# Gathering plain node rows for two of every eight edge tiles while the wide tables are written, in a four-layer graph network

### What does this kernel compute?

```python
# first layer: a weight for each edge type
msg = sum over r of (h[src] * (etypes == r)[:, None]) @ weight[r]
x = x + segment_sum(msg, dst)
# second layer: plain mean of h[src]; third: an edge MLP on h[src], h[dst], edge_attr
# fourth layer: attention
q         = h[dst] @ Wq + bq
key_base  = h[src] @ Wk1 + W_r.mean(-1)[edge_type] @ Wk2 + bk
scores    = (q . key_base)[:, None] + q @ (rule_emb[rule_ids] @ Wk3).T
mean_attn = mean over rules of segment_softmax(scores / 8, dst)
msg       = h[src] @ W_r[edge_type]
x = x + relu(layernorm(segment_sum(msg * mean_attn, dst) + bias))
```

### Which lines change?

With WHOLE = (12, 16), tiles 6 and 7 of each of the first 12 groups of L0 and of the first 16 groups of L3 are no longer taken from the wide table. A plain table of `h` is stored first, and Pool gathers 24 and 32 tiles of 64-value rows from it before it waits for the wide table. In the loop over the groups, each pair of tiles is transposed (TensorE), copied (ScalarE), multiplied by all types' weights (TensorE), masked by type and summed over types (VectorE) into its two places of the ring; in L3 the key half is made by two further matmuls and a copy. L3's clearing of the sums moves behind its first chunk.

```diff
+        WHOLE = (12, 16)
...
+        def ahead_of(l, k):
+            return 2 if l in (0, 3) and k < WHOLE[l // 3] else 0
+        def fetched(l, k):
+            return tiles_in(k) - ahead_of(l, k) - (picks_of(k) if l == 1 else 0)
...
 # SyncE
+            plain_table(h[:], table1_d, "h", 1)
             tables_out(0, table0_d)
...
+            plain_table(h[:], table1_d, "h", 7)
             tables_out(1, table3_d)
...
 # GpSimd
+            def gather_ahead(l, rows_):
+                for i in range(2 * WHOLE[l // 3]):
+                    t = i // 2 * SG + SG - 2 + i % 2
+                    nc.gpsimd.indirect_dma_start(rows_[:, i, :], None, table1_d[:, :],
+                                                 bass.IndirectOffsetOnAxis(ap=tile_idx1[:, t:t + 1], axis=0)).then_inc(s("ahead_in"), 16)
+            pool.wait_ge(s("first_sources"), 1)
+            pool.wait_ge(s("plain_table_out"), 32)
+            gather_ahead(0, ahead0)
             pool.wait_ge(s("tables_made"), 1)
...
-                for t in range(k * SG, k * SG + tiles_in(k) - (picks_of(k) if l == 1 else 0)):
+                for t in range(k * SG, k * SG + fetched(l, k)):
...
+            pool.wait_ge(s("plain_table_out"), 128)
+            gather_ahead(3, ahead3)
             for b in range(4):
                 pool.wait_ge(tab[b], 32 * len(range(b, NT, 4)))
...
 # VectorE, L0 (of_type3 in L3 is alike: 2 products of 512 and a sum of 1024)
+            def of_type0(k):
+                place = (k * SG + SG - 2) % PLACES
+                dve.wait_ge(s("ahead_done"), k)
+                for half in range(2):
+                    dve.wait_ge(s("ahead_mm"), 2 * k + half + 1)
+                    for q in range(2):
+                        V.tensor_tensor(sides[:, q, R0 // 2 * half:R0 // 2 * (half + 1), :], room[2 * half + q].rearrange("p (r d) -> p r d", d=D),
+                                        type0[:, 2 * k + q, R0 // 2 * half:R0 // 2 * (half + 1)].unsqueeze(2).broadcast_to([P, R0 // 2, D]),
+                                        ALU.mult).then_inc(s("ahead_read"), 1)
+                dve.wait_ge(s("ahead_read"), 4 * k + 5)
+                if k >= TRING:
+                    dve.wait_ge(s("used"), k - TRING + 3 + 3)
+                V.tensor_reduce(got0[:, place:place + 2, 0:D], sides.rearrange("p q r d -> p q d r"), AX, ALU.add).then_inc(s("ahead_done"), 1)
             def first_layer():
+                of_type0(0)
                 for g in range(G):
                     dve.wait_ge(s("used"), g + 1)
                     onehots(g, g % 2)
+                    if g + 1 < WHOLE[0]:
+                        of_type0(g + 1)
...
 # TensorE, L0
+            def turned0(k):
+                pe.wait_ge(s("ahead_read"), 1 if k == 0 else 4 * k - 2)
+                T.transpose(room[0][:, 0:P], ahead0[:, 2 * k:2 * k + 2, :].rearrange("p t d -> p (t d)"), ident[:]).then_inc(s("ahead_T"), 1)
+            def typed0(k):
+                pe.wait_ge(s("ahead_sb"), k + 1)
+                for half in range(2):
+                    if k:
+                        pe.wait_ge(s("ahead_read"), 4 * k - 1 + 2 * half)
+                    for q in range(2):
+                        hf = slice(q * D, (q + 1) * D)
+                        last = T.matmul(room[2 * half + q], aheadT0[hf, k % 2, :], w0[hf].rearrange("p r d -> p (r d)")[:, 512 * half:512 * half + 512],
+                                        start=True, stop=True)
+                    last.then_inc(s("ahead_mm"), 1)
...
+                    if l == 0 and g + 1 < WHOLE[0]:
+                        typed0(g + 1)
+                    if l == 0:
+                        pe.wait_ge(s("ahead_done"), min(g + 1, WHOLE[0]))
...
 # TensorE, L3
+            def typed3(k):
...
+                for q in range(2):
+                    hf = slice(q * D, (q + 1) * D)
+                    T.matmul(acc[:, 512 * q:512 * q + 512], aheadT3[hf, k % 2, :], wr3[hf].rearrange("p r d -> p (r d)"), start=True, stop=True)
+                T.matmul(acc[:, 1024:1024 + P], aheadT3[:, k % 2, :], wk1_both, start=True, stop=False, skip_group_check=True)
+                last = T.matmul(acc[:, 1024:1024 + P], typeT[:, k // 8, :], rel_rows[:, 2 * (k % 8):2 * (k % 8) + 2, :].rearrange("p q d -> p (q d)"),
+                                start=False, stop=True, skip_group_check=True)
...
                     query(g, b, n)
+                    if g + 1 < WHOLE[1]:
+                        typed3(g + 1)
+                    if g + 2 < WHOLE[1]:
+                        turned3(g + 2)
...
-            clear_sums()
             for c in range(SC):
                 chunk(pe, c, step3(c))
+                if c == 0:
+                    pe.wait_ge(s("ahead_read"), 81)
+                    pe.wait_ge(s("ahead_keys"), WHOLE[1])
+                    clear_sums()
                 mix(c)
```

More of the change, by code:

```diff
@@ L96, in network @@
         PLACES = 64
+        WHOLE = (12, 16)
+        QR0 = D + NR
         got = early(P, [PLACES * W])
@@ L198, in network @@
         rule_e = sb("rule_e", [P, P, NR])
+        assert SG * WHOLE[0] <= P and 2 * WHOLE[0] * D <= NT * QR0 and 2 * WHOLE[0] * (R0 + 1) <= P * NR
+        ahead0 = qn_room[:, 0:2 * WHOLE[0] * D].rearrange("p (t d) -> p t d", d=D)
+        type0 = rule_e.rearrange("p s r -> p (s r)")[:, 0:2 * WHOLE[0] * R0].rearrange("p (t r) -> p t r", r=R0)
+        type0_i = rule_e.rearrange("p s r -> p (s r)")[:, 2 * WHOLE[0] * R0:2 * WHOLE[0] * (R0 + 1)].bitcast(i32).rearrange("p (k q) -> p k q", q=2)
+        sides = ohT.rearrange("p b j k -> p (b j k)").rearrange("p (q r d) -> p q r d", q=2, d=D)
+        aheadT0 = msg.rearrange("p b j d -> p (b j d)")[:, 0:2 * P].rearrange("p (b k) -> p b k", b=2)
+        assert 2 * R0 * D == 2 * SG * P
         pack = early(P, [SC, 4, P], i32)
@@ L237, in network @@
         prob_m = uvT[:, P * NR:2 * P * NR].rearrange("p (s r) -> p s r", r=NR)
+        assert WHOLE[1] <= PIECES[0] and 2 * WHOLE[1] <= 2 * P // R3 and 2 * P * NR + 2 * WHOLE[1] * D <= 2 * C
+        ahead3 = uvT[:, 2 * P * NR:2 * P * NR + 2 * WHOLE[1] * D].rearrange("p (t d) -> p t d", d=D)
+        oh_room = oh.rearrange("p b j k -> p (b j k)")
+        typeT = oh_room[:, 0:2 * P].rearrange("p (c k) -> p c k", c=2)
+        sides3 = oh_room[:, 256:256 + 2 * R3 * D].rearrange("p (q r d) -> p q r d", q=2, d=D)
+        type3_room = oh_room[:, 1280:1280 + 2 * P]
+        type3 = type3_room[:, 0:2 * WHOLE[1] * R3].rearrange("p (t r) -> p t r", r=R3)
+        aheadT3 = oh_room[:, 1536:1536 + 2 * P].rearrange("p (b k) -> p b k", b=2)
+        type3_i = oh_room[:, 1792:1792 + 2 * WHOLE[1]].bitcast(i32).rearrange("p (k q) -> p k q", q=2)
+        sel = oh_room[:, 1824:1832]
+        of_eight = oh_room[:, 1840:1856]
+        rel_one = oh_room[:, 1856:1856 + D]
+        h_room = h.rearrange("p t d -> p (t d)")
+        rel_rows = h_room[:, 0:16 * D].rearrange("p (c d) -> p c d", d=D)
+        wk1_both = h_room[:, 16 * D:16 * D + P]
+        assert R3 * 16 == P
         RING3 = 2 * P * W
+        got3 = flat[:, RING3:RING3 + PLACES * 2 * D].rearrange("p (t d) -> p t d", d=2 * D)
         assert RING3 + PLACES * 2 * D <= SLOTS * (D - 3) and 2 * P * NR <= C
@@ L330, in picks_of @@
             return PICK if k % 2 and 1 <= k // 2 <= PICKS else 0
+        def ahead_of(l, k):
+            return 2 if l in (0, 3) and k < WHOLE[l // 3] else 0
+        def fetched(l, k):
+            return tiles_in(k) - ahead_of(l, k) - (picks_of(k) if l == 1 else 0)
         def tiles_landed(eng, l, k):
             b = k % TRING
[L336 to L340, removed]
+            of_layers = sum(fetched(n, q) for n in range(l) for q in range(b, TG, TRING))
+            eng.wait_ge(tile_gat[b], 16 * (of_layers + sum(fetched(l, q) for q in range(b, k + 1, TRING))))
         EARLY = 6
@@ L417, in _ @@
             for j, name in enumerate(("src", "edge_type_16", "edge_type_8")):
-                sp.dma_start(tile_pack[:, j, 0:SC - 1, :], a[name][0:(SC - 1) * P * P].rearrange("(c p k) -> p c k", p=P, k=P)).then_inc(s("tiles_in"), 16)
+                sp.dma_start(tile_pack[:, j, 0:SC - 1, :], a[name][0:(SC - 1) * P * P].rearrange("(c p k) -> p c k", p=P, k=P)).then_inc(s("tiles_in" if j else "sources_in"), 16)
                 sp.dma_start(tile_pack[0:TE - 1 - (SC - 1) * P, j, SC - 1, :],
@@ L439, in tables_out, with plain_table @@
                     table_out(l, n, n % 4, table)
+            def plain_table(src_, table, signal, count):
+                for k, (t0, t1) in enumerate(HALVES):
+                    sp.wait_ge(s(signal), count + k)
+                    sp.dma_start(table[t0 * P:t1 * P, :].rearrange("(t p) d -> p t d", p=P), part(src_, t0, t1)).then_inc(s("plain_table_out"), 16)
+            plain_table(h[:], table1_d, "h", 1)
             tables_out(0, table0_d)
@@ L458, in _ @@
                 sp.dma_start(ea_slot_d[START[c]:START[c] + ROWS_OF[c], :], ea_rows[0:ROWS_OF[c], :]).then_inc(s("ea_slot_out"), 16)
[L460 to L463, removed]
```

(119 more changed lines are left out.)

### Where does the old version spend its time?

The page is one execution under the profiler, slowest core; times in us unless marked ns, Lnnn a source line. Parts: engine busy times, 40 slices in busy tenths (PEclk is TensorE's granted clock), DMA queues, the critical chain, the costliest instruction groups (busy, mean ns, idle before and its releaser), DMA issues.

```text
span 2204.9 us, 28258 instructions
## 1 busy us (share of the span) xinstructions
PE 1467.5 (67%) x8188; PEld 1345.5 (61%) x8188; DVE 1010.2 (46%) x3405; ACT 477.7 (22%) x1108; POOL 1442.7 (65%) x1509
## 2 busy tenths in 40 slices
PE   7343333333569999986898889988583337657773
PEld 3243333333469999986887888888553327646773
DVE  6221111111388888855333333333442235555587
ACT  4100000000069888712101010011221111111120
POOL 2577777777377777762777777775027777777750
PEclk9655555555578898867555555555666556656686
DMA  7623131313111221212333333332073223323220
GB/s 257 217 44 102 26 102 27 83 27 73 27 34 42 47 47 43 46 22 50 65 67 63 70 62 70 62 67 53 1 281 81 77 75 81 80 71 81 72 68 15
DMA packets 153147, 158.63 MB, mean 72 GB/s; under 512 B 101641, under 2 KB 105273, under 8 KB 152028
## 3 DMA queue, kind: packets, MB, share of 16 engines
q0 software_dynamic: 48352, 69.47, 14.1%
q1 hardware_dynamic: 104652, 87.36, 13.8%
HBM read 119.76 MB, written 44.36 MB: 74 GB/s over the span
## 4 chain that ended last, share of the span: by engine, by line
POOL 56%; issue 19%; PE 12%; DVE 7%; DMA 4%; ACT 1%; SPq 1%; DVEq 0%; POOLq 0%; ACTq 0%
POOL flat L539 56%; PE ps L1231 4%; PE ps L1249 3%; DMA table<-flat 2%; PE ps L1206 1%; DVE oh L732 1%; PE ps L1443 1%; PE ps L1181 1%; DMA flat<-table,flat 1%; DVE flat L753 1%; PE ps L1190 1%; PE ps L1218 1%; DVE var L619 0%; ACT flat L1081 0%; DVE uvT L612 0%
## 5 line engine op out<-in xcount | busy, mean ns | idle before, releaser
L539 POOL DMA_INDIRECT flat<-table,flat x1085 | 1044.5, 963 | 442.3 <-issue 328.5
L1249 PE MATMUL ps<-flat,oh 128*128 x1664 | 322.9, 375 | 341.4 <-DMA flat<-table,flat 323.0
L732 DVE TENSOR_SCALAR oh<-iota_n,drel 128x128 f32<-128x128 f32 x1248 | 265.3, 302 | 617.1 <-PE ps L1249 427.0
L539 POOL DMA_INDIRECT flat<-table,tile_idx x391 | 379.1, 969 | 225.2 <-issue 118.5
L1249 PEld LDWEIGHTS ps<-flat,oh 128*128 128x128 f32 x1664 | 307.1, 286 | 356.6 <-issue 355.1
L1391 PE MATMUL ps<-qn,ohT 128*128 x832 | 170.2, 389 | 103.6 <-DVE ohT L738 101.1
L1231 PE MATMUL ps<-uvT,flat 128*128 128x192 bf16 x2200 | 218.6, 269 | 15.5 <-ACT flat L1085 15.2
L1218 PE MATMUL ps<-msg,oh 128*128 128x64 f32 x832 | 186.9, 418 | 59.4 <-ACT msg L1103 59.4
L1391 PEld LDWEIGHTS ps<-qn,ohT 128*128 128x128 f32 x832 | 159.4, 295 | 109.7 <-issue 109.5
L1231 PEld LDWEIGHTS ps<-uvT,flat 128*128 128x128 bf16 x2200 | 212.3, 109 | 21.1 <-issue 15.8
L1218 PEld LDWEIGHTS ps<-msg,oh 128*128 128x128 f32 x832 | 177.7, 325 | 68.1 <-issue 68.0
(11 more groups left out here) (282 smaller groups left out, 1218.1 us busy)
## 6 DMA issues: line engine op xcount, KB each, us to landing
table<-flat SPq DMA_DIRECT2D x52, 512.0 KB, 4.4
drow<-slot_node SPq DMA_DIRECT2D x104, 256.0 KB, 3.5
flat<-table,flat POOLq DMA_INDIRECT x1085, 2.5
flat<-edge_attr_by_slot SPq DMA_DIRECT2D x52, 128.0 KB, 3.8
flat<-table,tile_idx POOLq DMA_INDIRECT x391, 2.6
edge_attr_padded<-edge_attr SPq DMA_DIRECT2D x1, 6250.0 KB
flat<-tile_source SPq DMA_DIRECT2D x22, 256.0 KB, 3.2
edge_attr_by_slot<-flat SPq DMA_DIRECT2D x2, 2048.0 KB, 6.8
```

Source lines behind the costliest of these rows:

```text
L539: nc.gpsimd.indirect_dma_start(dest(t % PLACES), None, table, at_).then_inc(tile_gat[k % TRING], 16)
L732: last = V.tensor_scalar(oh[:, b, j, :], iota_n[:], drel[:, bass.ds(g * SG + j, 1)], None, ALU.is_equal)
L1249: last = T.matmul(acc[:, bass.ds(n[j] * pitch + shift, width)], oh[:, b % 2, j, :], got[:, bass.ds(place[j], width)], start=False, stop=Tr ...
```

### What were the times without the change?

| what | before |
|---|---|
| time, median of 3 runs | 2211.79 us (2205.06 to 2216.82) |
| the profiled execution: its own time, its span | 2206.75 us, 2204.9 us |
| busy in the span: PE, DVE, ACT, POOL | 1467.5, 1010.2, 477.7, 1442.7 us |
| chain that ended last: POOL gathers (L539) | 56% of the span, and "issue" 19% |
| gathers at L539: L0 to L2 (index tile in `flat`), and L3 (`tile_idx3`) | 1085 and 391 |
| first and last of the L3 gathers issued | 1637.1 and 2134.0 us |
| first gather of L0 issued | 66.9 us |
| indirect (software) DMA queue | 48352 packets, 69.47 MB, 14.1% of 16 engines' span |
| DMA busy share while the L0 table is written (20 to 60 us) | 0.84, at 325 GB/s |
| granted TensorE clock, 20 to 60 us and 100 to 350 us | 1.00 and 0.50 |

### What happened to the run time?

The kernel now needs 2.9% less time.

| | before | after |
|---|---|---|
| time, median of 4 runs each | 2208.43 us | 2144.12 us |
| ratio of after to before | | 0.9708, 95% interval 0.9671 to 0.9744 |
| the profiled execution: its span | 2204.9 us | 2140.8 us |
| gathers from the wide tables in L0 and L3 | 391 and 391 | 367 and 359 |
| first wide gather of L0 issued; first and last of L3 | 66.9; 1637.1 and 2134.0 us | 69.3; 1610.3 and 2066.5 us |

Line 583 is the gather line (539 of before), 571 the gathers made ahead; the new work is at 1454 (matmuls with all types), 802 (products by type) and 808 (sum over types) in L0, and at 1570, 1019 and 1025 in L3. First the source view of the two gather lines: count, duration in ns (least, median, most), first and last start.

What follows compares the result with a forecast made beforehand. Pool's issue of gathers was taken to bound the first and last layers. From 2212 us, 70 us of gathers (30 and 40) leave and 12 us (5 and 7) of DMA sharing return: 2153 us, range 2138 to 2182.

Steps and rivals of the forecast that it cites:

- Pool's issue of indirect gathers: First and last layers: Pool's issue bounds both, 1.25 and 1.26 us a gather; moving 24 and 32 saves 30 and 40 us.
- the last layer's gathers would just fit ahead of its table: Last layer: 32 gathers, 40 us, can start once the plain table is stored, some 40 us before the wide one completes.
- What was given back: Table writes of first and last layers: moved gathers share the DMA engines, 0.21 us each, charged 5 and 7 us.
- VectorE's work: First layer, per group: one-hots, products and sum together 7.6 us, to fit under Pool's six remaining gathers, 7.5 us.
- The sum of 2048 values: First layer, VectorE, per group: the sum takes about 2.4 us.
- Eight one-hots: First layer, VectorE, per group: eight one-hots take 2.4 us.
- four products: First layer, VectorE, per group: four products of 512 take 2.8 us.
- The ring: First layer's 12 groups: Pool can go four or five groups ahead, so at most a few us are lost.
- The bad case: Both layers, half clock: serial steps, some 17 and 14 us a group against 10.2; ends near 2283 us; slower 0.04.
- 2212: Whole kernel: the time before the change, in us, from which the forecast subtracts 70 and adds 12.

### Why was the prediction right in its time, and where a term was off?

**What bounded the kernel.** The prediction took Pool's issue of indirect gathers, about 1.25 us each, as the bound of the first and last layers. That was right and is the main cause of the outcome: 24 and 32 gathers left the path, 24 x 1.25 and 32 x 1.26, together 70 us. In the traces the stretch from the first to the last issue of a wide gather fell from 494.0 to 463.6 us in the first layer and from 496.9 to 456.2 us in the last: 30.4 and 40.7 us. That the last layer's gathers would just fit ahead of its table was right too: the last of them ended at 1607.2 us, and Pool waited another 3.0 us for the table. When Pool issued the same number of wide gathers again, with all the new work kept, the kernel took 2215.04 us, 0.4% more than before. With the first layer changed alone it saved 28.7 us, with the last alone 34.0 us.

**What was given back.** The prediction charged 12 us for gathers that share the DMA engines with the table write, from the mean engine time of a gather over the whole launch. This term was mis-sized. In the first layer the gathers and not the table set the start: the table's last block landed at 67.8 us against 66.1 before, the last gather made ahead ended at 69.0 us, and the first wide gather came 2.4 us later than before, because the 24 gathers, from 38.4 us on, are a little longer than Pool's gap. It need not come out so. With the first layer alone changed the block landed at 70.8 us, and the first wide gather followed at 71.6, so there the table came last. With the last layer alone changed, where only the store of the plain table is added ahead of the first layer's wide table, the block landed at 67.3 us; so not all of the delay is the gathers'. In the last layer the write took 3 to 4 us more (38.7 us against 35.6; with the last layer alone changed 40.0). Its rate hardly moved (377 GB/s to 372), so what the gathers cost was not far from their bytes: 32 x 32 KB at 372 GB/s is 2.8 us, where the charge for this layer was 7. The page "DMA: Bandwidth & Descriptors" of the Trainium skill, section "Queues, rings and completion order", says that a DMA engine takes turns between the queues that have work, a packet at a time. The trace agrees as far as it can show it: both went on through the stretch, at a summed 372 GB/s with the DMA engines 0.97 busy.

**VectorE's work.** The prediction put a group of the first layer at 7.6 us on VectorE. The total came out, 7.6 us wherever VectorE did not wait, but by luck, as its terms were off both ways. The sum of 2048 values was put at 2.4 us and took 3.62. Eight one-hots, put at 2.4 us, took 1.7, and four products, put at 2.8, took 2.5: these were priced by the mean duration of one (302 ns for a one-hot), but eight in a row ran in 1.7 us and not in 2.4, as instructions that followed one another there overlapped.

The price of the sum came from one over neighbouring values (1024 in 1.2 us); the new one steps 64 values between those that it adds, and takes 1.77 ns for each value read against 1.19. The one in the last layer, of the same form, took 1.90 us for 1024. The trace of the kernel after has sums of one size that differ in this:

```profile
L989 DVE TENSOR_REDUCE oh<-oh 128x64 f32<-128x512 f32 x1 | 1.0, 1033 | 0.0
...
L1041 DVE TENSOR_REDUCE base<-msg 128x8 f32<-128x512 f32 x52 | 35.7, 686 | 1.8
...
L1098 DVE TENSOR_REDUCE base<-uvT 128x128 f32<-128x512 f32 x2 | 1.4, 686 | 1.5 <-ACT uvT L1290 1.5
```

All three read 512 values. Over neighbours, 8 sums of 64 (L1041) and 128 sums of 4 (L1098) take 686 ns alike, so how many sums are made is not what costs; the 64 sums over values 64 apart (L989) take 1033. The page "SBUF — State Buffer" of the Trainium skill, section "Door 1: The DMA port swizzle", says that accesses that leave a line of 16 bytes pay for it. The two kinds of sum here differ as that says, but no run varied the step alone.

**The ring.** That what VectorE needs over Pool's pace would be taken up by Pool's lead of four or five groups was right, and little of the lead was needed: Pool had issued the wide gathers of the twelve groups by 159 us, the last of the twelve sums ended at 175.8, and Pool waited for consumers in the first layer for 0.3 us, as before. The room is not large. When VectorE made each sum over types of the first layer twice, 11.3 us a group, Pool waited 19.0 us and the kernel took 17.6 us more. The bad case, in which each group's steps run one after another at some 17 us, did not come.

**What was not in the sum.** The profiled execution after has 3.4 us more between its last gather and its end (74.3 us against 70.9). The windows of the last softmax chunk show it at a lower granted clock, 0.80 before and then 0.60 after:

```profile
2146.00:2160.00 14.00, 5.55 (x41) 4.62 (x40) 9.70 (x41) 0.51 (x2) 0.00 (x0) 0.80 0.01 2
```
```profile
2078.60:2096.00 17.40, 9.00 (x47) 7.87 (x46) 9.91 (x42) 0.51 (x2) 0.00 (x0) 0.60 0.01 1
```

The kernel with the first layer's sums made twice has the same code there and took 70.7 us, the one that issues the wide gathers again took 71.5, and the one with the last layer alone changed took 73.9. So it is not put down to the change, and its cause stays open. The account of the two profiled executions then closes: 71.1 us of gathers, less 2.4 at the start, 1.2 between the end of the first layer and the first gather of the last (the longer table write, less 2 us elsewhere), and 3.4 at the end, is the 64.1 us between the spans. 2153 us was forecast (its rounded terms add up to 2154) against 2144.12 measured. Of these 9 us 3.4 lie in the start: 2212 was the median of three runs of before, and with a fourth it is 2208.43. The rest is the charge of 12 us, where about 6 were given back, 70 of gathers less the 64.3 that the medians show.

### What carries over to other kernels?

Where one engine's issue rate bounds a stage and the same engine stands idle ahead of it, work that can start on less input is worth its issue time, nearly in full (here 64.3 of 70 us), even if it costs other engines more than it replaces. Price what shares a saturated DMA by its bytes at the rate of that stretch (here 2.8 us, with 3 to 4 measured), and compare the end of the moved work with the end of the wait: whichever is later sets the start. A ring hides a slower consumer only up to its depth, so look at how long the producer waited, not at how busy the consumer is. Price short instructions of one kind by their busy time over their count, and not by the mean of one, and price an operation from a row with the same access pattern.

### What did the runs show of the hardware?

An indirect gather of 128 rows took Pool 0.94 us and some 0.30 us between two, whether it moved 256 or 512 bytes a row and whether the DMA engines were 0.14 or 0.97 busy. VectorE's sums over float32 values 64 apart took 1.03, 1.90 and 3.62 us for 512, 1024 and 2048 values, those over neighbours 0.69 and 1.22 us for 512 and 1024. A mean granted clock of 0.641 to 0.649 instead of 0.621 to 0.638 left the kernel no faster (2215.04 us against 2209.13) where Pool issued as many wide gathers as before.
